# An early-fusion transformer block on one core: texts are sent ahead of images, a group's two powers run ahead of GpSimd's transfers, and a copy changes places with an exponent

## The chip, the core and the metric

The kernel runs on one NeuronCore of a Trainium2 chip. Its engines run side by side and meet through semaphores: TensorE (PE, matmuls, with its weight loads as PEld), VectorE (DVE), ScalarE (ACT), GpSimd (POOL) and SyncE (SP), which does nothing but start transfers. ACT and POOL also start transfers of their own. The metric is the device time of one execution in microseconds (us).

## What is computed

The reference, cut to its steps:

```python
h = gelu(unfold(x) @ tok_weight + tok_bias)          # 32 images, 4 image tokens each
h = concatenate([h, txt], axis=1)                    # 4 + 128 text tokens, 64 features
h = h + attention(layernorm(h))                      # one head, no mask
y = layernorm(h)
sx = einsum('bsh,ndh->bnsd', y, hl_w) + hl_b         # 4 heads of 16 features
q, k, v = per head and expert (4 experts share k, v) # causal attention for each expert
gs = softmax(gate(out)); mixed = sum_e out_e * gs_e  # gates over the experts
hn = norm(mixed + resid)                             # over 16 features, with a power of -1/2
hx = norm(fc2(relu(fc1(fx))) + fx)                   # the second norm, again a power
h = h + (hx * softmax(hx @ fgate))                   # gates over the heads
```

## The kernel before

The program is written by hand: each engine has one list of instructions, in the order of its code, and waits on semaphores. Nothing is scheduled by a tool, so the order of the code is the order on the engine.

**The front** (lines 551 to 623 and 1123 to 1349). SP sends the images `x` into `xs2` (line 553) and the texts in four chunks of eight (`text`, line 556). ACT sends `k64`, a second copy of the images shifted by one column (line 800) and the constants `kA`, which hold the identity for turning tiles. POOL sends the token weights. For each text chunk DVE centres (`center1`), ACT squares, DVE sums (`variance1`), POOL takes a power of -1/2 (`rs1`) and DVE scales (`scale1`). TensorE turns the scaled chunk (`turn_tokens`), ACT copies it out (`turned`), and TensorE makes keys' products (`make_z`) and values (`make_v`). The image tokens go another way: 13 matmuls with the token weights (lines 1615 to 1620, here "the image projection"), a gelu on ACT (`tok_gelu`), a turn (`tok_turned`), a norm, and then `tok_keys`, `tok_z` and `tok_v`. After `tok_v` come the `scores` of the first group of four batches. Gelu and exponent are in two tables of ACT: a load stands behind the gelu.

**The main part** (`step_b` on every engine). One step handles one batch element in a pipeline: step s projects element s + 2, runs the first pass (`pass1`, whose row maxima go back into the stacks) of element s, the second pass (`pass2`) of s - 1 and weighs the values of s - 2. The operands of the passes are stacks in bfloat16 (`qstack`, `kstack`), built from three parts of each projection: ACT's `high` and `mid`, and POOL's `low`. SP sends the first two parts into the stacks, POOL the third (`send_soft`, lines 662 and 664). `pass1(b, 0)` waits for all the parts of b. Every second step also has a tail part: DVE's `tail_max`, ACT's `exp_tail`, POOL's `own_ends` (`pt_end`, line 735), and a turn on TensorE (`tail_turn`, lines 1914 and 1916).

**The groups.** The result of every four elements (later three) is finished as a group g, in slots k = 0 to 8, each at the step `FIRST[g] + SIZES[g] + 1 + k`. Slot 2 holds the power of the first norm (`deviation1`, line 701) and slot 6 that of the second (`deviation2`, line 710). With groups of four, slot 2 of group g and slot 6 of group g - 1 fall into one step: steps 11, 15, 19, 23 and 27. Here such a step is called A and the two that follow B and C. `c_head_gates` (line 1527) on DVE waits for the second power in step B, then POOL's `c_affine` (line 717) waits for DVE. Slot 3 (`c_fxT`, line 1017, a copy of turned tiles on ACT, which TensorE's `c_first`, line 1956, waits for) and slot 0 (`c_gexp`, line 1003, the exponent of the gates) meet in one step only where groups of three begin: steps 28 and 31.

Of the kernel before, what the change touches and what calls it, by code (L numbers as in the profile page):

```python
# [20 lines left out]
B = 32  # L21
NTOK = 4
NTXT = 128
S = NTOK + NTXT
D = 64
NH, NE, HD = 4, 4, 16
HP = 32
PH, PW, STEP = 64, 25, 12
PW2 = (PW + 1) // 2
# [132 lines left out]
def fusion_kernel(nc, x, txt, tokw, ca, c128, c64, masks, out, dbg=None):  # L162
    ctx = ExitStack()
    with ctx:
# [387 lines left out]
        def _(sp):  # L552
            sp.dma_start(xs2[0:PH], x.rearrange("b c r w -> r (b c) w")).then_inc(s_x_in, 16)
            for q in range(CHUNKS):
                rows = slice(q * CB, (q + 1) * CB)
                sp.dma_start(text[:, rows, :], txt[rows, :, :].rearrange("b t d -> t b d")).then_inc(s_txt[q], 16)

# [55 lines left out]
        def _(pool):  # L613
# [124 lines left out]
            def step_b(s):  # L738
# [18 lines left out]
                if BUFS <= s + 2 < B:  # L757
                    send_soft(s + 2)
                g = c_at(s, 6)
                if g is not None:  # L760
                    deviation2(g)

# [35 lines left out]
        def _(act):  # L798
            act.dma_start(k64[:], c64).then_inc(s_k64, 16)
            act.dma_start(xs2[PH:P, :, 0:D - 1], x.rearrange("b c r w -> r (b c) w")[:, :, 1:D]).then_inc(s_x_in, 16)  # L800
            act.dma_start(kA[:], ca).then_inc(s_ca, 16)
# [105 lines left out]
            for c_ in range(CHUNKS):  # L907
                square1(c_)
            tok_gelu()
# [3 lines left out]
            turned(0, banks[0])  # L913
            turned(1, banks[1])
            tok_out()
            turned(2, banks[2])
            tok_square()
            turned(3, banks[3])
# [135 lines left out]
            def step_b(s):  # L1054
# [24 lines left out]
                if 0 <= s - 1 < B:  # L1079
                    exp_main(s - 1, 2)  # L1080
                    exp_main(s - 1, 3)
                c_part(s, 0, c_gexp)
                c_part(s, 1, c_square1)
                c_part(s, 3, c_fxT)
# [39 lines left out]
        def _(dve):  # L1124
# [212 lines left out]
            scale1(2)  # L1337
            dve.wait_ge(s_ka, KA.at("tok"))
            tok_center(tok[:], k_st, k_xc[:], "ns")
            scale1(3)  # L1340
# [268 lines left out]
        def _(pe):  # L1609
# [5 lines left out]
            pe.wait_ge(s_x_in, 32)  # L1615
            pe.wait_ge(s_w_in, 16)
            for i in range(PW2):
                mm = pe.matmul(banks[7][0:D, 0:P], tokw_sb[:, i, :], xs2[:, :, 2 * i:2 * i + STEP * (NTOK - 1) + 1:STEP],
                               start=(i == 0), stop=(i == PW2 - 1))
            mm.then_inc(s_kp, 1)  # L1620
            pe.wait_ge(s_ca, 16)

# [159 lines left out]
            tok_turned()  # L1782
            turn_tokens(2, banks[2])
            turn_tokens(3, banks[3])
            make_z(0, banks[4])
# [3 lines left out]
            tok_keys()  # L1789
            make_z(2, banks[1])  # L1790
            make_v(2, banks[2])
            tok_z()
            make_z(3, banks[3])
# [349 lines left out]
```

## Time and profile before

| what | value |
|---|---|
| three timed runs | 395.58, 398.56, 399.05 us; median 398.56 |
| the profiled execution | 395.83 us, of which the span of the program's instructions is 393.9 us |
| busy, share of the span | PE 82%, DVE 70%, ACT 50%, POOL 48% |
| granted TensorE clock, mean | 0.935 |
| HBM read and written | 4.59 MB and 1.08 MB |

The profile is of one execution. Times in it are counted from the first instruction. An engine is "busy" while one of its instructions runs; an idle stretch in front of an instruction is shown in square brackets with what ended it. A DMA row on an engine with a small q is the issue of a transfer, not the transfer. The granted clock is 1.00 at the 2.4 GHz level of TensorE and 0.50 at the 1.2 GHz level.

### The profile page before, as it was taken

The page shows a single profiled execution, that of the slowest core. Times are in us where ns is not written, and L with a number is a line of the kernel's source. Part 1 is how long each engine was busy: PE and PEld are TensorE (multiplying, and loading weights), DVE is VectorE, ACT ScalarE, POOL GpSimd, SP SyncE. Part 2 cuts the span into 40 slices and gives each one's busy share as a digit, 9 for nine tenths or more (in the row PEclk, how much of TensorE's full clock was granted, in tenths as well). Part 3 has the DMA queues.
Part 4 walks back from the last instruction along what each step waited for, and adds up shares of the span by engine and source line. Part 5 has one row for each costly group of instructions (what it writes and reads, how often), then busy time and mean ns, then how long its engine had stood idle before and what let it go on. Part 6 is the DMA issues. An engine that isn't in the chain of part 4 may idle for free.

```text
span 393.9 us, 8452 instructions
## 1 busy us (share of the span) xinstructions
PE 323.6 (82%) x2823; PEld 205.9 (52%) x2823; DVE 276.0 (70%) x740; ACT 195.7 (50%) x524; POOL 190.8 (48%) x269
## 2 busy tenths in 40 slices
PE   1768989966999899989989898998989979986330
PEld 1546767743565466655556564555655545544210
DVE  4736788655555966877795796789589688767543
ACT  1252666544455546565556555556565555553210
POOL 4350132458635372348428634832962682343641
PEclk9959999999999999999999999999999998997555
DMA  9740000233443333222322222232223131100000
GB/s 168 134 163 2 2 1 2 60 78 84 100 106 83 86 83 75 62 56 67 72 66 63 61 70 61 67 75 55 67 63 78 45 75 46 25 1 15 0 11 20
DMA packets 54492, 24.13 MB, mean 61 GB/s; under 512 B 31120, under 2 KB 53328, under 8 KB 54448
## 3 DMA queue, kind: packets, MB, share of 16 engines
q1 hardware_dynamic: 47472, 16.88, 19.1%
q0 software_dynamic: 2768, 3.72, 3.7%
q10 hardware_dynamic: 4208, 2.98, 2.9%
q8 instruction: 23, 0.38, 0.4%
q14 instruction: 21, 0.17, 0.1%
HBM read 4.59 MB, written 1.08 MB: 14 GB/s over the span
## 4 chain that ended last, share of the span: by engine, by line
PE 32%; DVE 26%; POOL 15%; issue 13%; ACT 6%; ACTq 1%; POOLq 0%; DVEq 0%
POOL arena L710 4%; PE bank L1889 3%; PE bank L1862 3%; DVE mx L1312 3%; PE bank L1876 3%; PE bank L1863 2%; DVE arena L1459 2%; POOL parts L652 2%; POOL arena L701 2%; PE bank L1673 2%; DVE arena L1457 1%; PE bank L1770 1%; PE bank L1774 1%; DVE rest L1285 1%; PE bank L1720 1%
## 5 line engine op out<-in xcount | busy, mean ns | idle before, releaser
L1312 DVE TENSOR_REDUCE mx<-bank 128x4 f32<-128x512 f32 (+1 forms) x96 | 63.6, 684 | 31.8 <-PE bank L1774 31.6
L980 ACT ACTIVATE o_flat<-bank 128x512 f32<-128x512 f32 x128 | 69.2, 591 | 22.2 <-PE bank L1863 22.1
L652 POOL TENSOR_TENSOR parts<-rest,parts 128x388 bf16<-128x388 f32 x32 | 29.5, 921 | 74.8 <-ACT parts L903 74.7
L1862 PE MATMUL bank<-masks_sb 128*128 128x512 bf16 x128 | 49.5, 387 | 0.0
L1863 PE MATMUL bank<-qstack,kstack 99*128 99x512 bf16 x128 | 49.2, 385 | 0.0
L1770 PE MATMUL bank<-masks_sb 128*128 128x512 bf16 x96 | 37.0, 386 | 9.5 <-DVE mx L1312 9.5
L899 ACT ACTIVATE parts<-bank 128x388 bf16<-128x388 f32 x32 | 15.8, 493 | 55.7 <-PE bank L1721 55.7
L1774 PEld LDWEIGHTS bank<-kstack,qstack 96*128 96x128 bf16 x512 | 30.9, 98 | 14.9 <-issue 0.5
L1774 PE MATMUL bank<-kstack,qstack 96*128 96x128 bf16 (+1 forms) x512 | 38.0, 207 | 0.0
L1876 PE MATMUL bank<-o_flat,va 128*32 128x512 f32 x256 | 35.0, 619 | 2.7 <-ACT o_flat L980 2.0
L1889 PE MATMUL bank<-k,o_flat 128*128 128x84 f32 x256 | 36.4, 286 | 0.2 <-DVE o_flat L1393 0.2
L1889 PEld LDWEIGHTS bank<-k,o_flat 128*128 128x128 f32 x256 | 34.1, 198 | 3.2 <-DVE o_flat L1393 0.7
L1770 PEld LDWEIGHTS bank<-masks_sb 128*128 128x128 bf16 x96 | 9.4, 98 | 33.3 <-DVE mx L1312 29.3
L1393 DVE TENSOR_TENSOR o_flat<-bank,nz 128x512 f32<-128x512 f32 x32 | 22.0, 687 | 5.1 <-issue 2.6
L662 POOL DMA_DIRECT2D qstack<-parts x32 | 18.7, 584 | 13.9 <-POOL parts L652 11.6
L701 POOL TENSOR_TENSOR arena<-arena,half_neg 128x16 f32<-128x16 f32 (+1 forms) x8 | 22.2, 2774 | 0.6
L710 POOL TENSOR_TENSOR arena<-arena,half_neg 128x16 f32<-128x16 f32 (+1 forms) x8 | 22.1, 2766 | 0.6
L1720 PE MATMUL bank<-sxT,k 128*128 128x128 f32 x128 | 21.8, 293 | 0.7
L692 POOL TENSOR_SCALAR nz<-sxT 128x128 f32<-128x128 f32 x32 | 21.0, 657 | 0.2
L903 ACT ACTIVATE parts<-rest 128x388 bf16<-128x388 f32 x32 | 16.7, 522 | 6.4 <-DVE rest L1285 6.4
L998 ACT ACTIVATE arena<-bank 128x336 f32<-128x336 f32 x33 | 14.6, 442 | 10.1 <-PE bank L1889 10.1
L1285 DVE TENSOR_TENSOR rest<-bank,parts 128x388 f32<-128x388 f32 x32 | 17.8, 556 | 0.7 <-ACT parts L899 0.4
(313 smaller groups left out, 693.0 us busy)
## 6 DMA issues: line engine op xcount, KB each, us to landing
qstack<-parts SPq DMA_DIRECT2D x160, 64.0 KB, 2.3
kstack<-parts SPq DMA_DIRECT2D x160, 16.5 KB, 1.9
qstack<-parts POOLq DMA_DIRECT2D x32, 64.0 KB, 2.3
arena<-in_txt SPq DMA_DIRECT2D x4, 256.0 KB, 9.3
h1c<-arena SPq DMA_DIRECT2D x8, 124.0 KB
k<-in_c ACTq DMA_DIRECT2D x1, 922.5 KB, 4.6
out<-arena SPq DMA_DIRECT2D x6, 128.0 KB, 2.2
arena<-in_masks ACTq DMA_DIRECT2D x1, 646.0 KB, 6.0
```

The lines of the kernel that those rows point to most:

```text
L652: pool.tensor_tensor(parts[b % BUFS][:, 2, :], rest[:], parts[b % BUFS][:, 1, :], ALU.subtract).then_inc(s_low, 1)
L701: pool.tensor_tensor(u.rs_1, u.eps_1, half_neg[:, 0:u.n * NH], ALU.pow).then_inc(s_crs1, 1)
L710: pool.tensor_tensor(u.rs_2, u.eps_2, half_neg[:, 0:u.n * NH], ALU.pow).then_inc(s_crs2, 1)
L980: act.activation(pT[:, n, :], banks[2 + n % 2][:, :], ACT.Exp).then_inc(s_ex, 1)
L1312: dve.tensor_reduce(dst, banks[k % 2][:, :].rearrange("p (a t) -> p a t", t=keys), axis=AX, op=ALU.max).then_inc(s_p1_free, 1)
L1720: pe.matmul(proj_bank(b)[:, j:HALF:NE // 2], c("wq")[:, j * P:(j + 1) * P], sxT[:, cols], start=True, stop=True)
L1770: pe.matmul(bank[:, :], ident_bf, mask, start=True, stop=False)
L1774: mm = pe.matmul(bank[:, i * keys:(i + 1) * keys], qstack[b % STACKS][0:ROWS, n, cols], kstack[b % STACKS][0:ROWS, n, 0:keys], start=False ...
L1862: pe.matmul(bank[:, :], ident_bf, mask_cols, start=True, stop=False)
L1863: pe.matmul(bank[:, :], kstack[b % STACKS][:, n, 0:MAIN], qstack[b % STACKS][:, n, :], start=False, stop=True).then_inc(s_p2, 1)
L1876: mm = pe.matmul(banks[4][HP * n:HP * (n + 1), :], va[b % BUFS][:, n, :], pT[:, n, :], start=True, stop=True)
L1889: mm = pe.matmul(bank[:, e * OC:(e + 1) * OC], src, c("wo")[:, e * OC:(e + 1) * OC], start=True, stop=True)
```

## The change

Seven pieces of code change places; no instruction is added or removed. On SP the texts are sent ahead of the images, on ACT the constants `kA` ahead of the shifted images. The image projection on TensorE moves behind the turns of the first two text chunks, with the later image steps each one or two places later. ACT's first two copies of turned chunks come ahead of the gelu. DVE scales the last chunk ahead of the image tokens' centring. In the main part POOL's `send_soft` moves behind `deviation2`, and ACT's `c_fxT` ahead of `c_gexp`.

```diff
--- before.py
+++ after.py
@@ -550,10 +550,10 @@
 
         @block.sync
         def _(sp):
-            sp.dma_start(xs2[0:PH], x.rearrange("b c r w -> r (b c) w")).then_inc(s_x_in, 16)
             for q in range(CHUNKS):
                 rows = slice(q * CB, (q + 1) * CB)
                 sp.dma_start(text[:, rows, :], txt[rows, :, :].rearrange("b t d -> t b d")).then_inc(s_txt[q], 16)
+            sp.dma_start(xs2[0:PH], x.rearrange("b c r w -> r (b c) w")).then_inc(s_x_in, 16)
 
             def send_h1(i):
                 if i == 0:
@@ -754,11 +754,11 @@
                 g = c_at(s, 2)
                 if g is not None:
                     deviation1(g)
-                if BUFS <= s + 2 < B:
-                    send_soft(s + 2)
                 g = c_at(s, 6)
                 if g is not None:
                     deviation2(g)
+                if BUFS <= s + 2 < B:
+                    send_soft(s + 2)
 
             def drain(g, k):
                 if k == 2:
@@ -797,8 +797,8 @@
         @block.scalar
         def _(act):
             act.dma_start(k64[:], c64).then_inc(s_k64, 16)
+            act.dma_start(kA[:], ca).then_inc(s_ca, 16)
             act.dma_start(xs2[PH:P, :, 0:D - 1], x.rearrange("b c r w -> r (b c) w")[:, :, 1:D]).then_inc(s_x_in, 16)
-            act.dma_start(kA[:], ca).then_inc(s_ca, 16)
 
             def square1(c_):
                 act.wait_ge(s_xc1, c_ + 1)
@@ -906,16 +906,16 @@
             act.activation(warm[:, 0:1], w("tok_b"), ACT.Gelu)
             for c_ in range(CHUNKS):
                 square1(c_)
+            turned(0, banks[0])
+            turned(1, banks[1])
             tok_gelu()
             act.dma_start(k128[:], c128).then_inc(s_cst, 16)
             act.dma_start(masks_f, masks).then_inc(s_mk, 16)
             act.activation(warm[:, 1:2], w("tok_b"), ACT.Exp)
-            turned(0, banks[0])
-            turned(1, banks[1])
+            turned(2, banks[2])
+            turned(3, banks[3])
             tok_out()
-            turned(2, banks[2])
             tok_square()
-            turned(3, banks[3])
             z_out(0, banks[4])
             z_out(1, banks[6])
             z_out(2, banks[1])
@@ -1079,9 +1079,9 @@
                 if 0 <= s - 1 < B:
                     exp_main(s - 1, 2)
                     exp_main(s - 1, 3)
+                c_part(s, 3, c_fxT)
                 c_part(s, 0, c_gexp)
                 c_part(s, 1, c_square1)
-                c_part(s, 3, c_fxT)
                 c_part(s, 7, c_hexp)
                 if s == B:
                     tile_out(TAIL_TILE)
@@ -1335,9 +1335,9 @@
             scale1(1)
             variance1(3)
             scale1(2)
+            scale1(3)
             dve.wait_ge(s_ka, KA.at("tok"))
             tok_center(tok[:], k_st, k_xc[:], "ns")
-            scale1(3)
             tok_variance(k_sq[:], k_st, "sq")
             v_out(0, banks[5])
             tok_norm()
@@ -1612,13 +1612,15 @@
             pe.wait_ge(s_w2c, 1)
             pe.matmul(banks[5][:, 0:NH * NH], w("center"), fg_g[:], start=True, stop=True)
             pe.matmul(banks[5][:, NH * NH:NH * NH + NH], w("fnb_all"), w("fg"), start=True, stop=True).then_inc(s_w2, 1)
-            pe.wait_ge(s_x_in, 32)
-            pe.wait_ge(s_w_in, 16)
-            for i in range(PW2):
-                mm = pe.matmul(banks[7][0:D, 0:P], tokw_sb[:, i, :], xs2[:, :, 2 * i:2 * i + STEP * (NTOK - 1) + 1:STEP],
-                               start=(i == 0), stop=(i == PW2 - 1))
-            mm.then_inc(s_kp, 1)
             pe.wait_ge(s_ca, 16)
+
+            def tok_project():
+                pe.wait_ge(s_x_in, 32)
+                pe.wait_ge(s_w_in, 16)
+                for i in range(PW2):
+                    mm = pe.matmul(banks[7][0:D, 0:P], tokw_sb[:, i, :], xs2[:, :, 2 * i:2 * i + STEP * (NTOK - 1) + 1:STEP],
+                                   start=(i == 0), stop=(i == PW2 - 1))
+                mm.then_inc(s_kp, 1)
 
             def turn_tokens(c_, bank):
                 pe.wait_ge(s_xn1, c_ + 1)
@@ -1779,18 +1781,19 @@
             pe.wait_ge(s_w2c, 3)
             turn_tokens(0, banks[0])
             turn_tokens(1, banks[1])
-            tok_turned()
+            tok_project()
             turn_tokens(2, banks[2])
             turn_tokens(3, banks[3])
+            tok_turned()
             make_z(0, banks[4])
             make_v(0, banks[5])
             make_z(1, banks[6])
             make_v(1, banks[0])
-            tok_keys()
             make_z(2, banks[1])
             make_v(2, banks[2])
+            tok_keys()
+            make_z(3, banks[3])
             tok_z()
-            make_z(3, banks[3])
             pe.wait_ge(s_zc, 1)
             make_v(3, banks[4])
             tok_v()
```

In the front, TensorE's list up to the keys of the image tokens read before (L1618 is the image projection, L1626 a turn of a text chunk, L1735 the turn of the image tokens, L1631 `make_z`, L1635 `make_v`; 8 rows):

```order
L1618 MATMUL bank7<-arena 64x128 [waits s_w_in,s_x_in]
L1618 MATMUL bank7<-arena 64x128 x12
L1626 MATMUL bank0<-kA,o_flat 128x128 [waits s_w2c,s_xn1,s_gmc,s_ca]
L1626 MATMUL bank0<-kA,o_flat 128x128 x3
L1626 MATMUL bank1<-kA,o_flat 128x128 [waits s_xn1]
L1626 MATMUL bank1<-kA,o_flat 128x128 x3
L1735 MATMUL bank7<-kA,tokT 128x64 [waits s_ka]
L1626 MATMUL bank2<-kA,o_flat 128x128 [waits s_xn1]
```

and reads now (the line numbers of the changed file are two or three higher):

```order
L1628 MATMUL bank0<-kA,o_flat 128x128 [waits s_w2c,s_xn1,s_gmc,s_ca]
L1628 MATMUL bank0<-kA,o_flat 128x128 x3
L1628 MATMUL bank1<-kA,o_flat 128x128 [waits s_xn1]
L1628 MATMUL bank1<-kA,o_flat 128x128 x3
L1621 MATMUL bank7<-arena 64x128 [waits s_w_in,s_x_in]
L1621 MATMUL bank7<-arena 64x128 x12
L1628 MATMUL bank2<-kA,o_flat 128x128 [waits s_xn1]
L1628 MATMUL bank2<-kA,o_flat 128x128 x3
L1628 MATMUL bank3<-kA,o_flat 128x128 [waits s_xn1]
L1628 MATMUL bank3<-kA,o_flat 128x128 x3
L1737 MATMUL bank7<-kA,tokT 128x64 [waits s_ka]
```

The image projection, with its wait for the images, has moved from the head of the list to between the second and the third turn, and the turn of the image tokens behind the fourth.

On POOL, a step A (here step 11) read before (L652 is `low`, L699 and L701 are `deviation1`, L662 and L664 `send_soft`, L708 and L710 `deviation2`, L692 the next step's `nonzero`, L717 `c_affine`):

```order
L652 TENSOR_TENSOR parts1<-rest,parts1 128x388 [waits s_mid]
L699 TENSOR_TENSOR arena<-arena,eps_hd 128x16 [waits s_cyn1,s_cvar1]
L701 TENSOR_TENSOR arena<-arena,half_neg 128x16 [waits s_crs1]
L662 DMA qstack1<-parts1 16x8x256 [waits s_low,s_p2]
L664 DMA kstack1<-parts1 16x4x132
L708 TENSOR_TENSOR arena<-arena,eps_hd 128x16 [waits s_cvar2]
L710 TENSOR_TENSOR arena<-arena,half_neg 128x16 [waits s_crs2]
L692 TENSOR_SCALAR nz0<-sxT 128x128 [waits s_uc]
L717 TENSOR_TENSOR arena<-arena,k128 128x256 [waits s_v7]
```

and reads now:

```order
L652 TENSOR_TENSOR parts1<-rest,parts1 128x388 [waits s_mid]
L699 TENSOR_TENSOR arena<-arena,eps_hd 128x16 [waits s_cyn1,s_cvar1]
L701 TENSOR_TENSOR arena<-arena,half_neg 128x16 [waits s_crs1]
L708 TENSOR_TENSOR arena<-arena,eps_hd 128x16 [waits s_cvar2]
L710 TENSOR_TENSOR arena<-arena,half_neg 128x16 [waits s_crs2]
L662 DMA qstack1<-parts1 16x8x256 [waits s_low,s_p2]
L664 DMA kstack1<-parts1 16x4x132
L692 TENSOR_SCALAR nz0<-sxT 128x128 [waits s_uc]
L717 TENSOR_TENSOR arena<-arena,k128 128x256 [waits s_v7]
```

Two transfers have moved behind two instructions; the same happens in steps 15, 19, 23 and 27.

## Rows read from the trace of the kernel before

**Rows 1.** The page's chain that ended last, by line.

```profile
POOL arena L710 4%; PE bank L1889 3%; PE bank L1862 3%; DVE mx L1312 3%; PE bank L1876 3%; PE bank L1863 2%; DVE arena L1459 2%; POOL parts L652 2%; POOL arena L701 2%; PE bank L1673 2%; DVE arena L1457 1%; PE bank L1770 1%; PE bank L1774 1%; DVE rest L1285 1%; PE bank L1720 1%
```

**Rows 2.** Transfers issued in the first 30 us: size, median time to landing.

```profile
arena<-in_txt SPq DMA_DIRECT2D x4, 256.0 KB, 9.3
...
arena<-in_x SPq DMA_DIRECT2D x1, 512.0 KB, 8.2
arena<-in_x ACTq DMA_DIRECT2D x1, 504.0 KB, 9.8
```

**Rows 3.** Windows of 2 us: busy PE, PEld, DVE, ACT, POOL; clock; DMA.

```profile
16.00:18.00 2.00, 1.16 (x6) 0.50 (x4) 1.78 (x3) 0.63 (x1) 1.86 (x2) 1.00 0.00 0
...
26.00:28.00 2.00, 2.00 (x6) 1.35 (x6) 0.00 (x0) 0.60 (x1) 0.65 (x2) 0.50 0.00 0
```

**Rows 4.** Timeline of the front: start, duration, instruction, [idle before].

```profile
7.08 0.15 DVE L1141 COPY hgb<-bank 128x4 f32<-128x4 f32 x1
...
11.27 5.89 PE L1618 MATMUL bank<-arena 128*64 128x128 f32 x26 [4.32 <-DMA arena<-in_x]
11.84 0.69 DVE L1152 TENSOR_REDUCE nsum<-arena 128x8 f32<-128x512 f32 x1 [4.62 <-DMA arena<-in_txt]
...
15.29 0.68 DVE L1152 TENSOR_REDUCE nsum<-arena 128x8 f32<-128x512 f32 x1
...
20.45 1.28 ACT L912 ACT_TABLE_LOAD   x1
...
20.76 1.11 PE L1626 MATMUL bank<-kA,o_flat 128*128 128x128 f32 x4 [1.34 <-DVE o_flat L1164]
...
25.76 1.12 PE L1626 MATMUL bank<-kA,o_flat 128*128 128x128 f32 x4 [1.38 <-DVE o_flat L1164]
...
26.67 1.92 PE L1631 MATMUL bank<-arena,gmat 128*128 128x512 f32 x2
...
29.33 1.02 PE L1631 MATMUL bank<-arena,gmat 128*128 128x512 f32 x2
...
36.51 1.17 PE L1646 MATMUL bank<-arena 64*128 64x132 f32 x16
```

**Rows 5.** POOL's timeline over one step A, B and C.

```profile
212.53 0.61 POOL L662 DMA_DIRECT2D qstack<-parts  x1
213.14 0.51 POOL L664 DMA_DIRECT2D kstack<-parts  x1
...
214.03 2.93 POOL L710 TENSOR_TENSOR arena<-arena,half_neg 128x16 f32<-128x16 f32 x1
...
218.67 0.64 POOL L717 TENSOR_TENSOR arena<-arena,k 128x256 f32<-128x256 f32 x1 [1.06 <-DVE arena L1539]
...
222.63 0.21 POOL L735 TENSOR_TENSOR pt_end<-pt_row,masks_sb 128x8 f32<-128x8 f32 x1
```

**Rows 6.** The 32 transfers of line 664: time from issue to landing.

```profile
DMA to landing us min/median/max: 1.8/2.2/4.0
```

**Rows 7.** Timeline of PE, DVE and ACT over the same steps.

```profile
217.00 0.33 DVE L1527 TENSOR_TENSOR arena<-arena 128x64 f32<-128x64 f32 x1 [1.21 <-POOL arena L710]
...
217.52 0.38 PE L1770 MATMUL bank<-masks_sb 128*128 128x512 bf16 x1
...
218.84 1.06 PE L1876 MATMUL bank<-o_flat,va 128*32 128x512 f32 x8 [0.27 <-ACT o_flat L980]
...
222.08 0.49 ACT L899 ACTIVATE parts<-bank 128x388 bf16<-128x388 f32 x1 [1.03 <-PE bank L1721]
...
222.90 0.27 PE L1916 MATMUL bank<-kA,pt_end 128*8 128x128 f32 x1 [0.75 <-POOL pt_end L735]
...
223.21 0.28 ACT L963 ACTIVATE ptT<-bank 128x128 f32<-128x128 f32 x1 [0.64 <-PE bank L1916]
```

**Rows 8.** Timeline: TensorE's `c_first` of groups 5 and 6, steps 29 and 32.

```profile
323.79 0.70 PE L1956 MATMUL bank<-arena,k 128*128 128x256 f32 x2 [2.38 <-ACT arena L1017]
...
350.35 0.70 PE L1956 MATMUL bank<-arena,k 128*128 128x256 f32 x2 [1.54 <-ACT arena L1017]
```

## The prediction

> **What bounds the kernel now.** I read the chain that ended last first, because it says which engines' work the end hangs on [rows 1]. It is spread thin: no line has over 4%, and the largest is the second power on POOL (line 710). The kernel passes the work from engine to engine, and a piece that is moved counts only where the next engine stands idle for it. So I read the timelines next, for the square brackets. In the front the first text's sum on DVE stands idle for 4.62 us until 11.84, although DVE was free at 7.23, and the image projection on TensorE for 4.32 us until 11.27 [rows 4]; both wait for transfers. In the main part DVE waits 1.21 us for the second power in every step B, POOL 1.06 us for DVE behind that, and TensorE 0.75 us for `pt_end` in step C [rows 5, 7]. This repeats in five places 33.8 us apart with the same numbers to 0.02 us. Near the end TensorE waits 2.38 and 1.54 us for the copy `c_fxT` [rows 8].
>
> **The change part by part: the front.** On SP the images (512 KB) landed 8.2 us after an issue in the first microsecond [rows 2]. Two text chunks are as many bytes in pieces of the same length, and now have that place. So the first should land at about half that time, before DVE is free at 7.23, and the second at about 9. The third comes, as the first did before, behind half a megabyte of SP's own queue while ACT's shifted images (504 KB) share the engines: I take 11.5, close to the 11.84 of that row [rows 2, 4]. DVE's first sum then starts at 7.25 instead of 11.84, 4.6 us sooner. The third chunk's sum was 3.45 us behind the first (15.29 less 11.84), so it would be due at 10.7 and is 0.8 late, and stands ahead of the second chunk's variance. The second turn on TensorE ended at 21.87 and so ends at 21.87 - 4.6 + 0.8 = 18.0.
>
> There the image projection now stands. Its images have landed: the same bytes cross in the same time, and no transfer ran after 16 us [rows 3], so its wait for them costs nothing; if they came later than 18.0, each microsecond would be lost. It takes 5.89 us and blocks the third and fourth turns, which are queued behind it and whose chunks are scaled by then (25.76 - 3.8 = 22.0 for the fourth). It ends at 23.9. The two turns took 1.1 us each at a granted clock of 0.50, the 1.2 GHz level [rows 3, 4]. Behind a dense 5.89 us I take half of that for each, an estimate: 24.9. From the end of the last turn to the first scores there were 36.51 - 26.88 = 9.63 us, in which the first `make_z` took 1.92 us where the second took 1.02 at the full clock. At full clock this is 8.7 us, so 33.6. The image tokens' own way (gelu, the table's load of 1.28 us, copies, norm) now starts at 23.9 and not at 17; it makes `tok_keys` later than the products beside it, for which I add 0.4, between 0 and the 1.28 us of the load. The scores start at 34.0 instead of 36.5: **-2.5 us**. Bounds: the projection at half its time (-5.4) and the second turn 2.5 us later (0). ACT's two copies ahead of the gelu wait for turns that end before the projection does, and cost nothing. The constants and masks sent behind the gelu land some 4 us later, and are read first after 60 us. DVE's scaling ahead of the centring finds its chunk ready.
>
> **The groups, steps A to C.** The two issues that the second power passes take 212.53 to 213.65, 1.12 us. So the power ends at 215.84, not 216.96. DVE's gates are freed 1.15 us sooner, POOL's `c_affine` 1.05 (it now waits for `nonzero`, which keeps its place), and `pt_end` comes at 221.6, not 222.63. Alone this would give back the 0.75 us in front of line 1916 and a little more, 0.9. On the other side the two transfers start 3.3 us later: the second is issued at 216.45 and, with the median of 2.2 us, lands at 218.65 [rows 5, 6]. TensorE wants to start the pass that waits for it at 217.52 [rows 7]. It now waits 1.15 us, and the passes, the weighing, `c_first` and the next projection queue behind. The 0.27 us that the weighing waited for ACT vanishes in it, which leaves 0.85: line 1916 starts at 222.85 instead of 222.90. What was `pt_end` becomes the late projection. ACT then takes the projection's copy (line 899) at 222.9 to 223.4 instead of 222.08, and it stands ahead of the tail's copy, which began at 223.21: 0.15 late. So each place costs +0.15 (bounds -0.75, were the transfer in time, and +1.95 at the longest landing of 4.0 us). Four of them: **+0.6 us**. The fifth is in the next term.
>
> **The end.** At step 29 `c_first` waited 2.38 us because `c_fxT` stood behind an exponent that waits for DVE. With the copy first, that wait goes. The late transfer of step 27 takes 0.8 of it again: **-1.6** (bounds 0 and -2.4). At step 32 the wait is 1.54 us, but the next instruction on TensorE needs the tail's exponent, which stays behind the gates' exponent on ACT and gains only that copy's time: **-0.4** (0 and -1.5). Slot 3 and slot 0 meet nowhere else.
>
> Sum: -2.5 + 0.6 - 1.6 - 0.4 = -3.9 us. The profiled execution took 395.83 us, 1.9 around its span of 393.9, which gives 391.9. But the four executions shown lie on two levels, 395.58 and 395.83, 398.56 and 399.05. The median, 398.56, is 2.7 above the profiled one, and a changed kernel may fall on either. I set the sum against the mean of the four, 397.3: **393.4 us**. A measurement of this kernel tells about 1%, 4.0 us, from no change; the forecast stands at that bound.
>
> **Rivals.** *The front gives nothing.* The three queues share the engines, so the texts may come later than I take, and each delay moves the projection, now in the path, with it. Were the second turn 2.5 us later, at 20.5, the front's term would be 0 and the total -1.4, 395.9. For it: the text's median landing was 9.3 us while others ran [rows 2]. Against: the images had the same neighbours and landed in 8.2.
>
> *The late transfer decides (slower).* Place: the first pass in step C, five times. Each microsecond of landing above 2.2 us costs one at each place, as the 0.75 us are used up. At the longest row, 4.0 us [rows 6], a place costs 1.95 and the fifth 1.8 more: 4 x 1.95 + 1.8 = 9.6, less the front's 2.5, the 1.6 and the 0.4, is +5.1: 402.4. It passes +1% from a landing of some 3.8 us. Against: the median of the 32 is 2.2 and the shortest 1.8.
>
> *Nothing is given back for the late transfer.* If `pt_end` is not what holds step C (its 0.75 us shows only that it came last), TensorE's 0.85 us are lost five times, +4.3, with -4.5 from the other terms: 397.1. The Trainium skill has this as a rule: "DMA: Bandwidth & Descriptors", in its rules for kernel authors, says to issue a transfer early, compute meanwhile and wait late; the change puts a power between the data and its transfer. The 2.2 us of the rows agree that the time is there to be covered; that the cover given up is missed in step C is shown by no row.
>
> *More than forecast.* The projection at half its time (-2.9 more), the transfers landing in 1.8 and the whole 2.4 us at step 29: about -8, 389.3. Against: 5.89 us is the only row that the projection has.
>
> **How the numbers follow.** Forecast 0.45, front nothing 0.2, nothing given back 0.12, late transfer 0.08, more 0.15. Of the forecast's own spread (some 2 us on either side) I put 0.29 beyond -1% and 0.16 within; with "more" and 0.03 of the first rival faster is 0.47, slower 0.08, within 1% 0.45. The range 388.5 to 397.5 leaves out the slower rival and the outer part of "more", and holds both levels for the forecast.
>
> **What would show it.** The first text's sum at 7.2 to 7.6; the projection at 17 to 19 for 5.9 us; the scores at 33 to 35. In each step B no idle time of DVE before line 1527; in step C TensorE idle about 1.1 us before the first pass, ended by POOL's transfer, and no wait for `pt_end`; the period of a group still 33.8 to 34.1. `c_first` at step 29 without a long wait for `c_fxT`. I would be wrong if the period moves by over 0.5 us, if the projection's length differs, or if the scores don't come sooner.

## The result

| kernel | median, us | runs | ratio to before, 95% interval |
|---|---|---|---|
| before, timed beside the changed kernel | 398.34 | 395.58 to 399.05 | 1 |
| changed | 392.68 | 392.41 to 393.42 | 0.9885 [0.9851, 0.9918] |
| best version of the experiments | 385.98 | 385.13 to 388.03 | 0.974 [0.9718, 0.9761] |

The changed kernel is 1.15% faster, and its time lies 0.7 us from the forecast of 393.4. Beside the experiments below, three series of before (31, 13 and 9 runs) gave medians of 396.43, 396.69 and 396.39 us, so some 2 us of the 5.7 between the two medians above are before's own scatter, and the change is worth nearer 3.7 us. A few executions are longer than the rest of their kernel; the ratios leave them out, and the profiles of e4 and e6 below are of such executions. The profiled execution of the changed kernel took 392.53 us with a span of 390.7, against 395.83 and 393.9.

**The front.** TensorE and DVE up to the first scores, which answer to [rows 4] (line numbers on TensorE are two or three higher: 1621 is the image projection, 1628 a turn, 1648 the scores):

```profile
5.52 0.69 PE L1611 MATMUL bank<-k 64*128 64x64 f32 x2 [5.52 <-DMA k<-in_c]
8.18 0.15 DVE L1141 COPY hgb<-bank 128x4 f32<-128x4 f32 x1
8.24 0.68 DVE L1152 TENSOR_REDUCE nsum<-arena 128x8 f32<-128x512 f32 x1
11.69 0.69 DVE L1152 TENSOR_REDUCE nsum<-arena 128x8 f32<-128x512 f32 x1
17.16 1.11 PE L1628 MATMUL bank<-kA,o_flat 128*128 128x128 f32 x4 [1.34 <-DVE o_flat L1164]
18.20 5.90 PE L1621 MATMUL bank<-arena 128*64 128x128 f32 x26
24.03 1.10 PE L1628 MATMUL bank<-kA,o_flat 128*128 128x128 f32 x8
34.58 1.17 PE L1648 MATMUL bank<-arena 64*128 64x132 f32 x16
```

The texts came as the forecast has it: the brackets that waited 4.62 us for them are gone, and the third chunk (11.69) stops nobody. But the first sum starts at 8.24 and not at 7.25, and its row has no bracket: DVE came straight from line 1141. That copy was at 7.08 before. It hangs on `k64`, which TensorE had at 4.08 us before and has at 5.52 now. The image projection stands where it was forecast (18.20, 5.90 us), and the two turns behind it take 0.55 us each. From there to the scores TensorE has no bracket: what fills the time is its own work. The window that answers to [rows 3] has a granted clock of 1.00 where 0.50 stood:

```profile
26.00:28.00 2.00, 2.00 (x12) 1.30 (x11) 0.37 (x2) 1.55 (x5) 0.00 (x0) 1.00 0.94 395
```

The scores start at 34.58, 1.93 us sooner (forecast: 2.5).

**The groups.** The same steps A, B and C as [rows 5, 7], from the timelines of POOL, DVE, TensorE and ACT:

```profile
210.56 2.91 POOL L710 TENSOR_TENSOR arena<-arena,half_neg 128x16 f32<-128x16 f32 x1
213.50 0.23 DVE L1527 TENSOR_TENSOR arena<-arena 128x64 f32<-128x64 f32 x1
214.04 0.51 POOL L664 DMA_DIRECT2D kstack<-parts  x1
215.97 0.38 PE L1772 MATMUL bank<-masks_sb 128*128 128x512 bf16 x1 [0.57 <-issue]
219.39 0.21 POOL L735 TENSOR_TENSOR pt_end<-pt_row,masks_sb 128x8 f32<-128x8 f32 x1
220.10 0.27 PE L1919 MATMUL bank<-kA,pt_end 128*8 128x128 f32 x1
```

All three brackets of before have gone: DVE's 1.21 us in front of line 1527, POOL's behind it and TensorE's 0.75 us in front of the turn that needs `pt_end`. In their place TensorE waits in front of the first pass of step C, here 0.57 us, in the other four places 0.89 to 0.98. The profile doesn't name the releaser ("issue"), but its landings do: the transfer issued at 214.04 landed at 215.88, and in all five places the pass starts 0.08 to 0.09 us behind that landing. So one wait has replaced three, and the period hardly moves. Counted by the `tail_max` (line 1411) that stands ahead of each step A, the four periods between the five places took 135.32 us before and take 135.61 now: +0.07 us each (forecast +0.15). The first two rows are before's, the others the changed kernel's:

```profile
169.96 0.29 DVE L1411 TENSOR_REDUCE nmt<-bank 128x1 f32<-128x132 f32 x1
305.28 0.29 DVE L1411 TENSOR_REDUCE nmt<-bank 128x1 f32<-128x132 f32 x1
...
167.53 0.29 DVE L1411 TENSOR_REDUCE nmt<-bank 128x1 f32<-128x132 f32 x1
303.14 0.29 DVE L1411 TENSOR_REDUCE nmt<-bank 128x1 f32<-128x132 f32 x1
```

Three of the four periods are longer than before's, by 0.13 to 0.27 us. The one that holds the rows above is 0.26 shorter, since its transfer landed in 1.84 us and the others in 2.17 to 2.27.

**The end.** `c_first` at steps 29 and 32, which answers to [rows 8]:

```profile
320.01 0.70 PE L1959 MATMUL bank<-arena,k 128*128 128x256 f32 x2
...
346.51 0.70 PE L1959 MATMUL bank<-arena,k 128*128 128x256 f32 x2
```

Neither waits any more. Step 29 is worth 1.70 us: `tail_max` behind it (line 1411) starts 3.85 us sooner than before, and ahead of it 2.14. Up to 0.4 us of the 1.70 may be the clock: before's stretch at the 1.2 GHz level from 325.5 us fell on the projection there, and DVE's line 1285 waited 0.44 us for the copy of it (326.94), where e2 below, at the full clock in that place, has no bracket. Then 1.6 us are lost at once, which no part of the change explains. In 3.4 us there TensorE ran at a granted clock of 0.51, the 1.2 GHz level, while it was busy throughout (columns as in [rows 3]):

```profile
335.00:338.40 3.40, 3.40 (x20) 2.39 (x19) 0.94 (x2) 2.17 (x5) 2.46 (x3) 0.51 0.02 4
```

Before has such stretches elsewhere, from 96.8 to 100.2 and from 325.5 to 328.9 us. From the last `tail_max` to the end the span is 1.0 us shorter (45.45 for 46.44 us). Only 0.56 of it is the change's. The other 0.46 comes where the 1.2 GHz level that lasts to the end begins: in before at 359.6 us, in the middle of a turn of results on TensorE, in the changed kernel at 362.4, behind it. The rows are that turn, in before, in the changed kernel and in e1 below, which has before's main part and gains the same 0.46:

```profile
359.16 1.59 PE L1889 MATMUL bank<-k,o_flat 128*128 128x84 f32 x8
...
356.39 1.13 PE L1892 MATMUL bank<-k,o_flat 128*128 128x84 f32 x8
...
356.49 1.13 PE L1892 MATMUL bank<-k,o_flat 128*128 128x84 f32 x8
```

### The profile page after: what moved, and what is told of

Same layout as the page of the kernel before. It is cut to its first block, busy times and chain, and to the rows that moved or that the text cites. A ratio compares the mean times of both kernels' runs of the same rounds, so it can differ in the third digit from the quotient of the medians.

```text
span 390.7 us, 8418 instructions
## 1 busy us (share of the span) xinstructions
PE 318.1 (81%) x2789; PEld 204.4 (52%) x2823; DVE 278.1 (71%) x740; ACT 195.0 (50%) x524; POOL 192.5 (49%) x269
## 4 chain that ended last, share of the span: by engine, by line
PE 44%; DVE 32%; issue 8%; ACT 6%; POOL 3%; DMA 2%; SPq 2%; ACTq 1%; DVEq 0%; POOLq 0%
PE bank L1879 4%; PE bank L1866 4%; PE bank L1892 4%; DVE mx L1312 4%; PE bank L1772 3%; PE bank L1722 3%; PE bank L1865 3%; PE bank L1776 3%; DVE arena L1459 2%; DVE rest L1285 2%; PE bank L1675 2%; PE bank L1621 1%; DVE arena L1457 1%; DVE arena L1497 1%; DVE o_flat L1393 1%
## 5 line engine op out<-in xcount | busy, mean ns | idle before, releaser
L652 POOL TENSOR_TENSOR parts<-rest,parts 128x388 bf16<-128x388 f32 x32 | 30.0, 937 | 75.8 <-ACT parts L903 75.7
L1772 PE MATMUL bank<-masks_sb 128*128 128x512 bf16 x93 | 36.1, 388 | 15.3 <-DVE mx L1312 9.9
L1865 PE MATMUL bank<-masks_sb 128*128 128x512 bf16 x97 | 37.5, 386 | 0.0
L1879 PE MATMUL bank<-o_flat,va 128*32 128x512 f32 x256 | 34.1, 605 | 1.8 <-ACT o_flat L980 1.5
L662 POOL DMA_DIRECT2D qstack<-parts x32 | 18.6, 580 | 14.0 <-POOL parts L652 9.9
L692 POOL TENSOR_SCALAR nz<-sxT 128x128 f32<-128x128 f32 x32 | 23.2, 726 | 0.4
L701 POOL TENSOR_TENSOR arena<-arena,half_neg 128x16 f32<-128x16 f32 (+1 forms) x8 | 22.2, 2775 | 0.6
L710 POOL TENSOR_TENSOR arena<-arena,half_neg 128x16 f32<-128x16 f32 (+1 forms) x8 | 22.0, 2753 | 0.6
L1722 PEld LDWEIGHTS bank<-sxT,k 128*128 128x128 f32 x128 | 17.4, 195 | 2.1 <-ACT arena L1024 1.7
```

The source lines that it names most:

```text
L652: pool.tensor_tensor(parts[b % BUFS][:, 2, :], rest[:], parts[b % BUFS][:, 1, :], ALU.subtract).then_inc(s_low, 1)
L692: pool.tensor_scalar(nz[b % BUFS][:], sxT[:, b * S:b * S + MAIN], 0.0, 0.0, ALU.is_equal, ALU.is_equal).then_inc(s_nz, 1)
L1722: pe.matmul(proj_bank(b)[:, j:HALF:NE // 2], c("wq")[:, j * P:(j + 1) * P], sxT[:, cols], start=True, stop=True)
L1772: pe.matmul(bank[:, :], ident_bf, mask, start=True, stop=False)
L1865: pe.matmul(bank[:, :], ident_bf, mask_cols, start=True, stop=False)
L1879: mm = pe.matmul(banks[4][HP * n:HP * (n + 1), :], va[b % BUFS][:, n, :], pT[:, n, :], start=True, stop=True)
```

## The experiments

**The three parts, each alone.** The front's moves alone (e1), POOL's order alone (e2), the copy alone (e3). Each is a piece of the change's diff, against before:

```diff
 # e1: all of the front's pieces: SP, ACT's transfers and turned copies, DVE, TensorE
+            turn_tokens(1, banks[1])
+            tok_project()
 # e2
-                if BUFS <= s + 2 < B:
-                    send_soft(s + 2)
                 if g is not None:
                     deviation2(g)
+                if BUFS <= s + 2 < B:
+                    send_soft(s + 2)
 # e3
+                c_part(s, 3, c_fxT)
                 c_part(s, 0, c_gexp)
```

> Only the moves in the front (texts ahead of the images, the projection behind the second turn, and what goes with them); the main part is that of before. My account: the first scores start at 34.6 us as in the changed kernel, 1.9 us sooner than before, and everything behind them is before's own shifted by that: halves of a group 14.7 and 19.1 us, DVE's 1.2 us wait for the second power, c_first's 2.4 us wait at step 29. Time about 1.9 us below before (ratio 0.995). Rival A, the main part takes the front's gain back: scores sooner, end as before (ratio 1.000). Rival B, the front is the whole of the measured gain: about 5 us (ratio 0.988).

> Only POOL's order in steps A is changed (both powers ahead of the third part's transfers). My account: DVE's wait in step B goes, the half of a group from step A to step C shrinks from 14.7 to 13.4 us, TensorE waits 0.6 to 1.0 us for the late transfer in step C, and the other half grows from 19.1 to about 20.4 us; the period moves by +0.05 to +0.3 us, five places together 0 to +1.5 us (ratio 1.000 to 1.004). Rival A, nothing is given back for the late transfer: 0.85 us lost five times, period 34.7, +4.3 us (ratio 1.011). Rival B, the earlier power is a gain of its own: period 33.1, -3.6 us (ratio 0.991).

> Only ACT's copy c_fxT is ahead of the gates' exponent. My account: nothing moves before step 28; at step 29 c_first starts 2.4 us sooner and at step 32 1.6 us sooner, of which the tail's exponent lets through 0.7: together -3.1 us (ratio 0.992). Rival A, the wait is only handed on, to the copy of the projection or to the next maxima: below -1 us (ratio above 0.9975).

| kernel | median, us | ratio, 95% interval | first scores | four periods | step 29 |
|---|---|---|---|---|---|
| before | 396.43 | 1 | 36.51 | 135.32 | |
| e1, front | 393.57 | 0.9969 [0.9927, 1.0012] | 33.60 | 135.28 | +0.95 |
| e2, powers | 396.11 | 1.0009 [0.9979, 1.0039] | 37.17 | 135.90 | -1.2 |
| e3, copy | 395.70 | 0.9970 [0.9948, 0.9993] | 37.82 | 135.32 | -0.80 |

(The last column is by how much the shift against before changes from 305.28 to 338.86 us; for e2 only up to 337.6, as a stretch at the 1.2 GHz level starts there, with which it is -0.7.) e1 has the front's gain and nothing else, and the main part doesn't take it back: the rows, more than the time, whose interval holds 1.000, show that both its rivals have fallen. Its front is instruction for instruction that of the changed kernel, yet the scores come 0.98 us sooner. Every row from `k64` on is moved by that amount (line 1611 at 4.56 for 5.52, the projection at 17.24 for 18.20). So here the landing of `k64` alone sets the front. The +0.95 at step 29 is one more stretch at the 1.2 GHz level, from 320 to 323.5 us.

e2 gives +0.145 us a period, which is the forecast's +0.15. TensorE waits 0.84 to 0.97 us for the transfer in four places and 0.58 in the last; the half from A to C is 1.3 us shorter and the other 1.45 longer. Rival A (nothing given back) and rival B (a gain of its own) have both fallen. In the last place, step 29, the powers alone gain 1.2 us: TensorE stood idle there for longer anyway, and the late transfer falls into that time.

e3 fell short of my account at step 29, by 1.6 us. The copy is early, `c_first` starts 2.4 us sooner, and the pass behind it then waits for DVE:

```profile
323.49 0.70 PE L1956 MATMUL bank<-arena,k 128*128 128x256 f32 x2
325.82 0.39 PE L1770 MATMUL bank<-masks_sb 128*128 128x512 bf16 x1 [1.63 <-DVE mx L1312]
```

This is its rival A: the wait is handed on, to DVE's row maxima, which stand behind the head gates and the gates' work. Step 32 gave 0.56 us, where my account had 0.7; behind it the same 0.46 of the clock follows as in the changed kernel.

**The late transfer taken away: the third part from SP (e4).** SP sends it in every step from the fourth element on, POOL no longer does.

```diff
                 if BUFS <= s + 2 < B:
                     send_rest(s + 2)
+                    send_third(s + 2)     # SP: waits s_p2, s_low; the two sends of send_soft
```

> The changed kernel, but from the fourth element on the third part is sent by SP as soon as it is made, not by POOL behind the two powers. My account, that the late transfer holds step C: TensorE's wait of 0.6 to 1.0 us before the first pass there goes, the first half stays at 13.4 us, the second falls back to 19.2 to 19.6, so the period is 32.6 to 33.1 instead of 33.9; five places give -4 to -6 us against the changed kernel: 387 to 389 us. Rival A, step C is held by something else that is as late (pt_end, or DVE's instructions slowed beside POOL's subtraction): the period stays at 33.6 to 33.9, about 392 us. Rival B, the transfer is later on SP's queue than on POOL's: period above 34, over 393 us.

395 to 401 us, median 397.74, ratio 1.0021 [0.9988, 1.0055]: rival B. Of its profile (400.66 us) only the waits are read. The costliest groups of the page show what TensorE waits for before the passes:

```profile
L1789 PE MATMUL bank<-masks_sb 128*128 128x512 bf16 x96 | 37.6, 392 | 19.1 <-DMA kstack<-parts 10.7
```

With the weight loads counted too, that is 26.5 us in 25 waits; in the changed kernel it is 4.0 us in 7, and 9.8 us with no named releaser, the waits of the steps C among them. A transfer's issue takes SP mostly 0.55 to 0.6 us, and it already starts ten for each element, so that it stood idle for 1.2 to 2.6 us of a step (2.4 from 202.07 to 204.49 in the changed kernel). With twelve it works with no pause of over 0.11 us from 198.7 to 242 us, and the parts are late. The edit made SP the bound; it says nothing on the powers, nor on SP sending the third part in steps A alone, which was not tried.

**The same from ACT, in steps A only (e5).** There ACT is idle for 2.55 us ahead of its copy of the projection (line 899 of the changed kernel).

```diff
                     exp_main(s - 1, 3)
+                if by_act(s + 2):         # steps 11, 15, 19, 23, 27
+                    send_third(s + 2)     # ACT: waits s_p2, s_low; POOL skips send_soft there
                 c_part(s, 3, c_fxT)
```

> The changed kernel, but in the five steps A ACT sends the third part behind its last exponent of the step, where it stood idle for 2.55 us, and POOL does not send there. The transfer then starts some 4 us before the two powers end. My account, that the late transfer holds step C: the 0.6 to 1.0 us that TensorE waits there before the first pass go, the half from A to C stays at 13.4 us, the other falls from 20.5 to about 19.6, the period from 33.9 to 32.9 to 33.1 us; five places give -4 to -5 us against the changed kernel, 388 to 389 us. Rival A, pt_end or DVE beside POOL's subtraction holds step C about as late: the period stays at 33.6 to 33.9, 391 to 393 us. Rival B, the two issues on ACT delay what stands behind them: period above 33.9, over 393 us.

389.63 us (388.40 to 393.24), ratio 0.9822 [0.9757, 0.9886]. Four periods take 132.90 us (168.35 to 301.25), 33.23 each: 0.68 less than in the changed kernel, and 0.1 above my account. The timeline of ACT and TensorE in one group (lines 992 and 994 are the issues, 909 the copy, 1794 the first pass, 1941 the turn of `pt_end`):

```profile
208.74 0.61 ACTq L992 DMA_DIRECT2D qstack<-parts  x1
209.38 2.01 ACTq L994 DMA_DIRECT2D kstack<-parts  x1
211.84 0.49 ACT L909 ACTIVATE parts<-bank 128x388 bf16<-128x388 f32 x1 [2.53 <-PE bank L1745]
215.31 0.38 PE L1794 MATMUL bank<-masks_sb 128*128 128x512 bf16 x1
219.82 0.27 PE L1941 MATMUL bank<-kA,pt_end 128*8 128x128 f32 x1
```

The two issues cost nothing (the copy still waits 2.53 us for TensorE), the pass has no bracket, and the turn of `pt_end` is 3.08 us sooner than in [rows 7], 0.87 more than the shift of the group. So the earlier power without the late transfer is worth the 0.9 us that the prediction gave it at that place, of which 0.6 lasts to the next group. (The two issues also leave POOL here, which makes `pt_end` 0.3 us sooner than in the changed kernel; TensorE waits for it in neither.)

**The late transfer made later (e10).** POOL sends it behind one more instruction, the next step's `nonzero`.

```diff
                     nonzero(s)
+                if c_at(s - 1, 6) is not None:
+                    send_soft(s + 1)      # and no longer at the end of step s - 1
```

> The changed kernel, but in steps A POOL sends the third part one instruction later still, behind the next step's zero mask (0.65 to 0.93 us). My account, that each microsecond of the transfer is one of TensorE's in step C: TensorE's wait before the first pass there grows from 0.6-1.0 to 1.2-1.9 us, and the half from C to A from 20.5 to about 21.2, period 34.5 to 34.8 us. Rival, the wait is covered by others in step C: the period stays at 33.8 to 34.1.

```profile
215.65 0.51 POOL L664 DMA_DIRECT2D kstack<-parts  x1
217.75 0.38 PE L1774 MATMUL bank<-masks_sb 128*128 128x512 bf16 x1 [1.36 <-issue]
```

TensorE waits 1.36 to 1.50 us, and four periods take 137.80 us (168.12 to 305.92): 0.55 more each, 34.45, just below my account and above its rival. The one run took 395.39 us. Counted from the group's step A the issue is 0.63 us later (215.65 - 202.48 for 214.04 - 201.50). So 0.63 us of lateness cost 0.55 us a period against the changed kernel and 0.47 against e2: most of it, as in the prediction's slower rival. Only the landing didn't grow as that rival needs: 1.8 to 3.9 us in the changed kernel and 1.8 to 4.6 here, with a median of 2.3 in both.

**The front's start (e6, e7).** e6 puts `k64` on SP's queue ahead of the texts; e7 leaves the transfers and changes DVE's order.

```diff
 # e6, SP's list and ACT's
+            sp.dma_start(k64[:], c64).then_inc(s_k64, 16)
             for q in range(CHUNKS):
...
-            act.dma_start(k64[:], c64).then_inc(s_k64, 16)
             act.dma_start(kA[:], ca).then_inc(s_ca, 16)
 # e7, DVE's list: the block on the constants, from the wait for s_gm to hgb, moves behind center1(0)
             center1(0)
+            dve.wait_ge(s_gm, 1)
...
-            center1(1)
             variance1(0)
-            center1(2)
+            center1(1)
             variance1(1)
             scale1(0)
-            center1(3)
-            variance1(2)
+            center1(2)
             scale1(1)
+            variance1(2)
+            center1(3)
             variance1(3)
```

> The changed kernel, but k64 is sent by SP ahead of the texts, not by ACT beside them. My account, that k64's landing, not the texts', sets the changed front: k64 lands at 4.1 us or sooner instead of 4.6 to 5.5, DVE's first text sum starts at 6.9 to 7.4 instead of 7.3 to 8.2, and everything up to the scores moves by the same amount: scores at 33.0 to 33.6, 0.3 to 1.4 us sooner. Rival, the third chunk's landing sets it: DVE waits for the third chunk, and the scores stay at 33.6 to 34.6.

> The changed kernel, but DVE centres the first text chunk ahead of the work on the gates' constants that waits for k64, and takes the second chunk's variance ahead of the third chunk's centring. My account, that DVE's own order is what is left in the front: the second turn ends at about 16.0 us instead of 17.3 to 18.3, the projection starts at 16.0 to 16.3 (the images landed at 15.8), and the scores come at 31.8 to 32.8 us, some 1.5 to 2 us sooner. Rival A, the images come after the second turn: each microsecond of that is lost, scores at 33 or later. Rival B, the last two chunks or the image tokens' own way set the scores: they stay at 33.6 to 34.6.

In e6 account and rival fell alike. `k64` landed no sooner (line 1611 at 5.22), and the first text came late: DVE's first sum started at 11.92 us after a wait of 3.89, and the scores at 39.27, with a granted clock of 1.00 up to there. The four issues of the texts took SP 9.76 us, as in before (9.95) and not 4.08 as in the changed kernel. In e6 ACT's half megabyte of images was issued at 1.17 us, before the first text at 1.39; in the changed kernel it follows at 2.02. Which of the two decides, SP's own order or the order between the queues, stays open. 396.72 us, ratio 0.9988 [0.9961, 1.0016].

e7's front did what its account said. DVE's first sum starts when the text lands, and everything behind is 2.0 us sooner. The projection now starts 0.05 us behind the landing of its images (16.16). The time shows less: 391.74 us, 0.9856 [0.9811, 0.9901], 0.9 us below the changed kernel, in four runs from 390.52 to 393.42; the profiled one lost 1.6 us to a stretch at the 1.2 GHz level at 236 us. The front's rows:

```profile
5.30 0.69 DVE L1144 TENSOR_REDUCE nsum<-arena 128x8 f32<-128x512 f32 x1 [1.29 <-DMA arena<-in_txt]
...
15.15 1.12 PE L1628 MATMUL bank<-kA,o_flat 128*128 128x128 f32 x4 [1.33 <-DVE o_flat L1156]
16.21 5.89 PE L1621 MATMUL bank<-arena 128*64 128x128 f32 x26
...
32.57 1.17 PE L1648 MATMUL bank<-arena 64*128 64x132 f32 x16
```

**Without POOL's order (e8), and the best version (e9).** e8 is the changed kernel with the piece of e2 taken back; e9 joins the pieces of e5 and e7.

> The front's moves and the copy ahead of the exponent, with POOL's order of before. My account: scores 1.9 to 2.9 us sooner, step 29 worth 0.8 (what the copy gave alone), step 32 1.0, halves of a group 14.7 and 19.1 us as before: 3.7 to 4.7 us below before (ratio 0.988 to 0.991), as good as the changed kernel, since POOL's order gave nothing over the groups but about 1 us in its last place (step 27), which is missing here. Rival, POOL's order is a loss in the changed kernel: then this one is at least 1 us faster than the changed kernel's 392.7.

> Both of the two edits that gained: ACT sends the third part in steps A (five places of 0.6 to 0.7 us) and DVE's front is in the new order (scores at 32.4 to 32.8 us instead of 34.5). My account: the two are in different stages and add up, so 2 us below the 389.6 of the kernel with ACT's transfer alone: 387 to 388 us, ratio 0.974 to 0.980, group period 33.2. Rival: the front's gain does not reach the end: 389 to 390 us.

e8: 392.09 us, 0.9851 [0.9809, 0.9892], the same as the changed kernel within the interval, with four periods of 135.28 us and the scores at 34.98, 0.4 us later than my account had them. POOL's order as the change has it gives nothing that these times show. Whether it costs up to 1 us, the rival, they leave open: three of e8's four runs lie from 390.75 to 392.92, those of the changed kernel from 392.41 to 393.42. By the rows POOL's order loses 0.3 us over the four periods and gains 0.9 at step 29. e9: 385.98 us, 0.974 [0.9718, 0.9761], scores at 32.11, four periods of 132.90 us. It is below e5 and e7 both, by more than my account; its interval just touches that of e5. Both gains reach the end.

## Why the prediction was right, step by step

**The front (-2.5; bounds -5.4 and 0).** Right in mechanism and nearly in size: 1.93 us in the two profiled executions. Over the fronts of all profiles the scores start at 36.51, 37.17 and 37.82 us with the images first, and from 33.60 (e1) to 34.98 (e8) in the six with the change's front: means 37.17 and 34.43, a gain of 2.74. The step that was mis-sized is "DVE was free at 7.23". I took the texts' landing from the images' place, and left `k64`'s where it was. It is sent beside them, was used at 3.70 to 4.08 us with the images first and at 4.56 to 5.52 with the texts first, and DVE's list starts with work that needs it. On the other side the 0.8 us that I took for a late third chunk didn't come in the changed kernel and e1, and came only in part elsewhere (DVE waits 0.32, 0.41, 0.58 and 0.69 us for that chunk in e5, e10, e8 and e4). It is by luck that the two nearly cancel, so that the projection stood where I had it (18.20 for 18.0). That the two turns cost half at the full clock was right, though 23.9 and two halves of 1.1 are 25.0 and not 24.9. The 0.4 us for the image tokens' own way was not a wait: TensorE has no bracket there, and its work from the last turn to the scores took 9.45 us where I had 9.1.

**The groups (4 x +0.15).** +0.07 in the changed kernel and +0.145 in e2. The two opposite halves of the term are shown separately: the power is worth -0.6 a period (e5), the late transfer +0.68 (the changed kernel less e5). I had put -0.9 and +1.05, and for TensorE's wait 1.15 us, where 0.57 to 0.98 was measured. What I gave the power at line 1916 (0.9) was measured there (0.87), but a part is lost behind it, for a reason given below. So the trade is right and its size partly luck. I had the 0.15 from ACT's copy of the projection, ahead of the tail's; in e2, counted from step A, line 1916 is 0.12 sooner than in before (223.17 - 204.17 for 222.90 - 203.78) and the tail's copy only 0.05 later, and the loss comes behind both, on DVE. The wait for `pt_end` was in four of the five places and not in the last.

**Step 29 (-1.6).** 1.70 measured, but by another way than the prediction's. It took 2.4 us for the copy and gave 0.8 back for the late transfer. Alone the copy gives 0.8 (e3, and e8 with 0.81), because DVE's maxima are next; alone the powers give 1.2 (e2), and `c_first` waits on for ACT. Together neither is left: 1.70. The two edits share one path here, and their gains don't add. That 1.6 came out is luck.

**Step 32 (-0.4; bounds 0 and -1.5).** Right, and nearly in size: 0.56 us. The tail's exponent, which TensorE needs next, stands behind the copy and the gates' exponent; with the copy gone it starts at 347.53, 2.28 us behind `tail_max`, instead of 2.73 (350.19 less 347.46). That 0.45 is the copy's time, as I had it. The turn of `pt_end` behind it gains 0.57 by the same count (348.21 and 350.99), since `c_first` no longer stands between. The rest of the 1.0 us is the clock's, as shown with the result.

**The rivals.** "The front gives nothing" fell to e1. "The late transfer decides" has its mechanism (e10) but not its size, since the landing didn't grow. "Nothing is given back" fell to e2: it needs +0.85 a period. (Its 397.1 counts the fifth place twice, as the 1.6 already had 0.8 for it; with four places it is 396.2.) "More than forecast" needs a projection of half the length, and it took 5.90 us.

**The sum.** By these rows the change is worth 1.93 in the front (2.74 over all fronts), less 0.3, and 1.7 and 0.56: 3.9 to 4.7 us, where I had 3.9; the medians differ by 3.7 when before is taken as 396.4. The front gave less than I had and the groups and step 32 gave more, and that these cancel is luck too. The two spans differ by 3.2, as the stretches at half clock fell otherwise: 1.93 + 0.5 - 0.3 + 1.7 - 1.6 + 0.56 + 0.46 = 3.2, in which 1.6 is the stretch at 335 us, 0.46 the later start of the last one, and 0.5 the one at 96.8 us in before, net of the changed kernel's own at 89 (the shift grows from 1.92 at 94.4 us to 2.43 at 109.4).

## What to carry to other kernels

When a power or any other work is put ahead of a transfer on the engine that issues both, look first for an engine that stands idle for the length of the issues: here ACT had 2.55 us free at the right moment, SP had too little to do it in every step, and moving the transfer turned an even trade into 0.6 us a group. When a queue's order is changed at the start of a program, list also the small transfers beside it and what each engine's first instructions wait for. Two waits that end within a microsecond or two of each other are costed together: each edit alone is worth only the distance to the other.

## What the hardware showed unexpectedly

**DVE is held up by POOL.** In the changed kernel line 1497 on DVE, 0.41 or 0.42 us in all nine of before's rows, takes 1.14 or 1.15 us in step C of four groups:

```profile
188.87 1.03 POOL L652 TENSOR_TENSOR parts<-rest,parts 128x388 bf16<-128x388 f32 x1 [2.62 <-ACT parts L903]
189.04 1.15 DVE L1497 SCALAR_TENSOR_TENSOR arena<-arena 128x256 f32<-128x256 f32 x1
190.11 0.18 DVE L1403 TENSOR_TENSOR u_tail<-bank,nz_t 128x32 f32<-128x32 f32 x1
```

It ends 0.29 us behind POOL's subtraction (189.90). The same befalls line 1559 in one row (1.06 for 0.42 us, at 324.64), where it meets line 652 as well. In the groups it is the earlier power that brought the two together (e1, without it, has one such row, 1.14 at 326.06). The Trainium skill, "SBUF — State Buffer", section "Who interferes with whom", says that a DVE instruction with two inputs in SBUF contends with a GpSimd instruction that reads SBUF, and that the ports they share are an exclusive lock. The rows agree: both lines have two such inputs, and line 1559 kept its 0.42 us where it had started ahead of POOL (188.70), whose subtraction then took 1.03 us for 0.92.

The 0.72 us delay what stands behind on DVE, and this is where a part of the power's gain was lost. In e2 ACT's exponent of the gates waits for DVE, where it had no wait in before (the last row):

```profile
225.68 1.14 DVE L1497 SCALAR_TENSOR_TENSOR arena<-arena 128x256 f32<-128x256 f32 x1
229.02 0.26 ACT L1003 ACTIVATE arena<-arena 128x64 f32<-128x64 f32 x1 [0.46 <-DVE arena L1443]
...
228.30 0.26 ACT L1003 ACTIVATE arena<-arena 128x64 f32<-128x64 f32 x1
```

Ahead of that wait ACT and TensorE were 0.27 to 0.29 us behind before's rows; the next DVE instruction that needs ACT (line 1507, 229.67 for 229.17) is 0.50 behind, and the rest of the group 0.51. That is some 0.2 us a group, more than the whole 0.12 us that this period lost. No run takes the meeting of the two away.

**The 1.2 GHz level comes at different places in each profile.** Short stretches at half clock lie at 96.8 and 325.5 us in before, 89 and 335 in the changed kernel, 320 in e1, 92, 338 and 351 in e2. Their price depends on the place: 0.95 us at 320 (e1), 1.6 at 335, and at 325.5 at most the 0.4 us named with the result. TensorE was busy throughout in the rows of 96.8, 325.5 and 335 us; in the 3.4 us just ahead of them, at the full clock, it was busy for 2.22, 1.58 and 2.46 us. In the front the level is a matter of the order: with the images first it holds from 20 to 26 us in all three profiles (0.50 to 0.52), with TensorE busy for 2.8 to 3.3 of these 6 us; in all six with the change's front TensorE is busy for the whole 6 us and the granted clock is 1.00.

**A queue's issues can take twice as long.** The four text transfers took SP 3.5 to 4.2 us to issue at the head of its queue, in eight profiles, and 9.3 to 10.0 us behind another transfer, in four, even one of 133.5 KB (e6). The cause is open.
